# One list of steps for every engine, or a list of its own for each

### What is the reference?

```python
x = x + _L0_xattn_ref(_layernorm(x), ctx, W_fc, W_q, W_k, W_v, ...)    # "0":  16 heads
x = x + _L0_ffn_ref(_layernorm(x), select_weight, lora_update, ...)    # "0f": picks one of 8 low-rank updates for each row
x = x + _L1_xattn_ref(_layernorm(x), ctx, itok, W_kvc, W_dq, ...)      # "1":  16 heads, latent keys, rotary, window of 8
x = x + _L1_ffn_ref(_layernorm(x), ln1_w, kv_d_w, ..., router_b)       # "1f": causal attention, then 1 shared + 2 of 7 experts
x = x + _L2_xattn_ref(_layernorm(x), ctx, mask)                        # "2":  one head
x = x + _L2_ffn_ref(_layernorm(x), weight, bias)                       # "2f": one product with signs of a weight
x = x + _L3_xattn_ref(_layernorm(x), ctx, ctx, mask_if1, w_q, ...)     # "3":  32 heads in 8 groups
x = x + _L3_ffn_ref(_layernorm(x), w_fc, w_proj)                       # "3f": relu squared, ternary weights
```

### What was edited?

`ORDER` is replaced by four lists. `PE_ORDER` also sets the rings of PSUM banks; `DVE_ORDER` also sets the place of the two stores. The set of steps stays as it was, and for each engine the order of the two streams against each other is new; `prep` and `masks` steps move too. Some waits that the common order had implied are now written out. `WARM` is unchanged and goes with its jobs.

```diff
-ORDER = [
-    ('0 ask', 0), ('0 z', 0), ('0 zT', 0), ('0 ask', 1), ('0 sup', 0), ('0 ref', 0), ('0 k', 0), ('0 v', 0), ('0 q', 0),
-    ('0 ref rows', 0), ('0 z', 1), ('0 zT', 1), ('0 sup', 1), ('0 s', 0, 0), ('0 k', 1), ('0 ref', 1), ('masks', 0),
-    ('0 s', 0, 1), ('0 v', 1), ('0 q', 1), ('0 ref rows', 1), ('0 t', 0, 0), ('0 s', 1, 0), ('0 s', 1, 1), ('0 av', 0, 0),
...
-    ('prep out', 0), ('prep 3', 0), ('prep kr',), ('1 qc', 0), ('1 kv', 1), ('1 q', 0, 0), ('1 q', 0, 1), ('1 k', 0),
-    ('1 kv', 0), ('prep out', 1), ('1 qT', 0, 0), ('1 qT', 0, 1), ('0f pick', 1), ('1 k', 1), ('0f onehot', 1),
...
-]
+PE_ORDER = [
+    ('0 zT', 0), ('0 ref', 0), ('0 sup', 0), ('0 k', 0), ('0 q', 0), ('0 sup', 1), ('0 s', 0, 0), ('0 s', 0, 1),
+    ('0 zT', 1), ('0 ref rows', 0), ('0 k', 1), ('0 ref', 1), ('0 v', 1), ('0 q', 1), ('0 ref rows', 1), ('0 t', 0, 0),
+    ('0 s', 1, 0), ('0 s', 1, 1), ('0 v', 0), ('0 t', 0, 1), ('0 av', 0, 0), ('0 av', 0, 1), ('1 kv', 1), ('0 ao', 0, 0),
+    ('0 ao', 0, 1), ('0 t', 1, 0), ('0 t', 1, 1), ('0 av', 1, 0), ('0 av', 1, 1), ('0 ao', 1, 0), ('0f zT', 0),
+    ('0 ao', 1, 1), ('prep sel',), ('0f sel', 0), ('prep query',), ('1 kv', 0), ('0f zT', 1), ('0f onehot', 0),
+    ('0f sel', 1), ('0f mod', 0), ('prep sums',), ('prep kr',), ('prep out', 0), ('1 zT', 0), ('0f onehot', 1), ('1 k', 0),
...
+]
+DVE_ORDER = [
+    ('0 ask', 0), ('0 z', 0), ('0 k', 0), ('0 ask', 1), ('0 z', 1), ('0 s', 0, 0), ('0 k', 1), ('0 s', 0, 1),
+    ('0 s', 1, 0), ('0 s', 1, 1), ('0 ao', 0, 0), ('0 ao', 0, 1), ('0f ask', 0), ('0f z', 0), ('0f zT', 0), ('0 ao', 1, 0),
+    ('0 ao', 1, 1), ('0f ask', 1), ('0f gate', 0), ('0f z', 1), ('0f pick', 0), ('0f zT', 1), ('masks', 0), ('0f gate', 1),
+    ('1 ask', 0), ('0f pick', 1), ('1 z', 0), ('prep sums',), ('prep 3', 0), ('1 ask', 1), ('1 k', 0), ('1 z', 1),
...
+]
+ACT_ORDER = [
+    ('0 zT', 0), ('0 ref', 0), ('0 sup', 0), ('0 q', 0), ('0 sup', 1), ('0 zT', 1), ('0 ref rows', 0), ('0 ref', 1),
...
+    ('1 kv', 1), ('0 t', 1, 0), ('0 t', 1, 1), ('0 av', 1, 0), ('0 av', 1, 1), ('0f zT', 0), ('0f sel', 0), ('prep sel',),
+    ('prep sums',), ('0f gate', 0), ('0f zT', 1), ('prep query',), ('0f sel', 1), ('1 kv', 0), ('0f onehot', 0),
...
+]
+POOL_ORDER = [
+    ('0 ask', 0), ('0 ask', 1), ('0 z', 1), ('prep sel',), ('0 z', 0), ('0 ref rows', 0), ('masks', 1), ('0f ask', 0),
+    ('0 ref rows', 1), ('0f ask', 1), ('masks', 0), ('1 ask', 0), ('1 ask', 1), ('1f ask', 0), ('1f ask', 1),
...
+]
 def jobs(in_score):
-    for step in ORDER:
+    for step in PE_ORDER:
@@ sync
-            for name, *of in ORDER:
+            for name, *of in DVE_ORDER:
@@ gpsimd
-            for name, *of in ORDER:
+            for name, *of in POOL_ORDER:
@@ scalar
-            for name, *of in ORDER:
+            for name, *of in ACT_ORDER:
                 elif name == "0 ref":
+                    act.wait_ge(loaded["fc"], 16)
@@ tensor
-            for name, *of in ORDER:
+            for name, *of in PE_ORDER:
                 elif name == "0 v":
-                    done(rows_out(free_bank(name, s)[:, 0:WIDTH], tB[s], W0["v"], WIDTH), name, s)
+                    bank = free_bank(name, s)
+                    pe.wait_ge(loaded["w0"], 16)
+                    moved(pe, "0 sup", s)
+                    done(rows_out(bank[:, 0:WIDTH], tB[s], W0["v"], WIDTH), name, s)
                 elif name == "0 ref":
+                    pe.wait_ge(loaded["fc"], 16)
                 elif name == "0 q":
+                    pe.wait_ge(loaded["w0"], 16)
                 elif name == "0 ref rows":
-                    done(turn_rows(free_bank(name, s), tA[s]), name, s)
+                    bank = free_bank(name, s)
+                    moved(pe, "0 ref", s)
+                    done(turn_rows(bank, tA[s]), name, s)
```

More of the change, by code:

```diff
@@ L77, in columns @@
     return out
-ORDER = [
[5 rows of a table removed]
-    ('0f gate', 0), ('0f pick', 0), ('prep query',), ('0f ask', 1), ('0f onehot', 0), ('0f mod', 0), ('1 ask', 0),
[24 rows of a table removed]
-    ('3f out', 0), ('store', 0), ('3f out', 1), ('store', 1),
+PE_ORDER = [
[24 rows of a table added]
+]
+DVE_ORDER = [
[15 rows of a table added]
+    ('store', 0), ('store', 1),
+]
+ACT_ORDER = [
[17 rows of a table added]
+]
+POOL_ORDER = [
+    ('0 ask', 0), ('0 ask', 1), ('0 z', 1), ('prep sel',), ('0 z', 0), ('0 ref rows', 0), ('masks', 1), ('0f ask', 0),
+    ('0 ref rows', 1), ('0f ask', 1), ('masks', 0), ('1 ask', 0), ('1 ask', 1), ('1f ask', 0), ('1f ask', 1),
+    ('1f res', 0), ('1f h ask', 0), ('1f res', 1), ('1f h ask', 1), ('2 ask', 0), ('2f ask', 0), ('2f z', 0), ('2 ask', 1),
+    ('3 ask', 0), ('3 z', 0), ('2f ask', 1), ('2f z', 1), ('3 ask', 1), ('3f ask', 0), ('3 z', 1), ('3f ask', 1),
 ]
```

### What does the profiler show before the change?

One profiled execution on the slowest core, in us unless ns is written; L12 is line 12 of the kernel. 1 busy time (PEld: TensorE's weight loads), 2 busy tenths in 40 slices (PEclk: granted clock), 3 DMA queues, 4 the chain that ended last, 5 costly groups with the idle time before them and its releaser, 6 DMA issues.

```text
span 214.6 us, 3684 instructions; the slowest of 8 cores (209.6 to 214.6 us)
## 1 busy us (share of the span) xinstructions
PE 190.2 (89%) x1362; PEld 143.8 (67%) x1362; DVE 140.3 (65%) x335; ACT 77.3 (36%) x183; POOL 32.3 (15%) x66
## 2 busy tenths in 40 slices
PE   7576998988998999898889989989797899999885
PEld 7565786776576779897565775546695355567673
DVE  1131769689996699974739834785455789885331
ACT  0431145474452342244242552230614151456130
POOL 3108330129401000010100022001022220001100
PEclk9787699999999999999999999999999999999999
DMA  5957999998200000000000000000000000000001
GB/s 138 232 138 243 270 337 320 324 336 287 86 0 0 3 0 0 3 0 0 2 3 0 0 3 0 0 0 0 3 0 2 0 5 0 3 0 3 0 0 49
DMA packets 5745, 14.97 MB, mean 70 GB/s; under 512 B 2528, under 2 KB 4192, under 8 KB 5216
## 3 DMA queue, kind: packets, MB, share of 16 engines
q1 hardware_dynamic: 5440, 14.33, 22.3%
q10 hardware_dynamic: 288, 0.41, 0.6%
HBM read 14.47 MB, written 0.26 MB: 69 GB/s over the span
## 4 chain that ended last, share of the span: by engine, by line
PE 64%; DVE 15%; issue 8%; ACT 7%; POOL 3%; DMA 2%; DVEq 0%; POOLq 0%; ACTq 0%
PE general_psum L921 11%; PE general_psum L936 10%; PE score_psum L936 7%; PE general_psum L928 5%; PE general_psum L1198 3%; PE general_psum L1114 3%; PE score_psum L1085 3%; DVE peak L655 3%; PE score_psum L963 3%; PE general_psum L1127 3%; PE score_psum L951 3%; PE score_psum L1176 3%; PE score_psum L1060 2%; ACT big L455 2%; POOL rstd L392 2%
## 5 line engine op out<-in xcount | busy, mean ns | idle before, releaser
L655 DVE TENSOR_REDUCE peak<-score_psum 128x8 f32<-128x1024 f32 (+1 forms) x22 | 24.9, 1133 | 8.7 <-PE score_psum L963 6.5
L392 POOL TENSOR_TENSOR rstd<-var_eps,minus_half 128x1 f32<-128x1 f32 (+1 forms) x18 | 10.7, 592 | 127.2 <-DVE var_eps L627 127.2
L518 ACT ACTIVATE probs<-general_psum 128x512 f32<-128x512 f32 (+1 forms) x42 | 22.2, 580 | 21.1 <-PE general_psum L921 21.1
L921 PE MATMUL general_psum<-const,shifted 128*128 128x128 f32 x194 | 25.8, 276 | 1.6 <-DVE big L676 0.9
L657 DVE TENSOR_TENSOR shifted<-score_psum,peak 128x1024 f32<-128x1024 f32 (+1 forms) x22 | 25.1, 1139 | 1.2 <-PE general_psum L921 0.4
L921 PEld LDWEIGHTS general_psum<-const,shifted 128*128 128x128 f32 x194 | 21.5, 141 | 6.4 <-issue 4.2
L455 ACT ACTIVATE zT<-general_psum 128x256 f32<-128x256 f32 x20 | 7.7, 383 | 22.5 <-PE general_psum L921 18.9
L936 PE MATMUL score_psum<-wm,zT 128*128 128x512 f32 x32 | 14.5, 595 | 0.0
L455 ACT ACTIVATE big<-general_psum 128x512 f32<-128x512 f32 x16 | 8.8, 598 | 8.1 <-PE general_psum L921 8.1
L921 PE MATMUL general_psum<-const,z 128*128 128x128 f32 x28 | 5.7, 284 | 6.6 <-DVE z L637 6.4
L943 PE MATMUL general_psum<-ones 128*128 128x128 f32 x58 | 9.9, 327 | 1.0 <-POOL ones L377 1.0
(11 more groups left out here) (224 smaller groups left out, 366.6 us busy)
## 6 DMA issues: line engine op xcount, KB each, us to landing
wm<-in_wm SPq DMA_DIRECT2D x1, 3072.0 KB, 30.0
w1o<-in_w1o SPq DMA_DIRECT2D x1, 2560.0 KB, 19.0
w1q<-in_w1q SPq DMA_DIRECT2D x1, 1280.0 KB, 16.5
w3f<-in_w3f SPq DMA_DIRECT2D x1, 1280.0 KB, 17.0
w1f<-in_w1f SPq DMA_DIRECT2D x1, 840.0 KB, 21.4
w<-in_w SPq DMA_DIRECT2D x1, 832.0 KB, 29.3
w<-in_w SPq DMA_DIRECT2D x1, 768.0 KB, 9.4
rows<-in_rows SPq DMA_DIRECT2D x1, 652.0 KB, 11.9
```

The costliest lines, as they stand in the source:

```text
L392: G.tensor_tensor(rstd[s][:, 0:n], var_eps[s][:, 0:n], minus_half[:, 0:n], ALU.pow).then_inc(power_out[s], 1)
L518: S.activation(probs_of(s, layer, g, a)[:, 0:n], bank[:, 0:n], ACT.Exp, scale=EXP_SCALE[layer])\
L655: now(V.tensor_reduce(top, heads(bank[:, 0:n * P], n), X_AXIS, ALU.max))
L921: ins = T.transpose(bank[:, b * P:b * P + P], source[:, b * P:b * P + P], ident)
```

### How long did it take before?

| | before |
|---|---|
| measured, median of 3 | 216.11 us |
| span of the profiled execution (slowest core, core 3) | 214.6 us |
| spans of its 8 cores | 209.6 to 214.6 us |
| TensorE busy (PE) | 190.2 us, 89% |
| VectorE busy (DVE) | 140.3 us, 65% |
| ScalarE busy (ACT) | 77.3 us, 36% |
| GpSimd busy (POOL) | 32.3 us, 15% |
| chain that ended last | PE 64%, DVE 15%, issue 8%, ACT 7%, POOL 3%, DMA 2% |

### Did it help?

Change in run time: -3.5%.

| | before | after |
|---|---|---|
| measured median | 215.62 us (4 runs) | 208.81 us (4 runs) |
| ratio, with 95% interval | | 0.9652 (0.9587 to 0.9717) |
| profiled execution, span of the slowest core | 214.6 us | 205.5 us |
| spans of its 8 cores | 209.6 to 214.6 us | 203.1 to 205.5 us |
| PE / DVE / ACT / POOL busy on the slowest core | 190.2 / 140.3 / 77.3 / 32.3 us | 185.8 / 140.4 / 76.4 / 29.6 us |

What follows compares the result with a forecast made beforehand. TensorE was taken to set the time, busy for 190.2 of 214.6 us, so an order could win back only its 24 us of waiting and its clock loss: 216.1 - 6.2 - 1.5 + 0.7 = 209.1 us, range 204.5 to 213.5.

Steps and rivals of the forecast that it cites:

- The early gap: Layer 0's start: TensorE's 3.4 us gap goes, with some 2.8 us of clock loss; together 6.2 us gained.
- VectorE's four softmax passes: Layer 0's attention: score groups start earlier, so these successive passes end about 6 us earlier and carry the gain on.
- Both lie mostly in the first 30 us.: TensorE's 24 us of waiting and its loss at a lower clock were both placed mostly at the kernel's start.
- The stages behind layer 0: More even streams from 0f to 1, layer 3 work filling gaps of 1f and 2: 1.5 us gained.
- An order can win back only the waits and the clock.: Whole kernel: no product is removed, so only TensorE's 24 us of waiting and its low-clock loss are recoverable.
- Against it: A possible short wait for w1o near 43 us and ScalarE's sums ahead of stream 0's gate: 0.7 us back.
- The folding of w1o: Transfer issued at about 23 us, landing near 42, wanted near 43 us: may wait a little, within 0.7 us back.
- the two sums of absolute values: ScalarE takes them before stream 0's gate; their cost is counted within the 0.7 us back.
- The slow rival: Head-of-line wait opens a 4 us gap, 3 us clock loss; VectorE's ternary step holds stream 1: 218.5 us; slower: 0.07.
- the 0.8 us net claimed for the rest: Everything but the start's 6.2 us: 1.5 us gained behind layer 0, less 0.7 us given back.

### Why the total was forecast well and its parts were not

**Main cause.** The kernel gained most behind its first attention, not at its start. Layers are named by number here and their feed-forward parts with an f, and each core works on two sequences as streams 0 and 1. Stream 0's way from its normalisation in 0f to that in 1f takes 52.9 us on every core where it took 55.8 to 55.9, and all that lies behind the first attention together takes 5.2 us less, of 6.8 us in the measured median. With the attention of layer 0 put back into its old order and everything else new, 0f to 1f kept its 52.9 us on all eight cores; with layer 0 alone in the new order the kernel took 214.21 us, a ratio of 0.9965.

**The early gap, forecast at 6.2 us: the step that failed.** The prediction took the 3.4 us that TensorE waited for stream 1's first normalised rows, added 2.8 us of low clock behind it, and carried both to the end. It read them on the slowest core alone. Stream 1's rows kept TensorE waiting for 2.4 to 3.4 us on three of the eight cores and for 0 to 0.8 us on five; six cores reached 0f at 33.2 to 34.4 us, the other two at 36.9 and 38.2. After, the median core arrives at 33.5 instead of 33.8 us and the slowest at 34.4 instead of 38.2: 0.3 and 3.8 us. VectorE's four softmax passes, forecast to end 6 us earlier, ended at 31.9 instead of 35.9 us on the slowest core. The cause named was real. With GpSimd's power moved ahead of the step that waits for the bias rows, and nothing else, TensorE didn't wait and the next products ran at full price, but the kernel took 213.62 us, 0.7% less.

The gap's price is the clock behind it and not the wait. In the kernel before, core 5 and then core 7:

```profile
...
16.75 0.41 PE L921 MATMUL general_psum<-const,z 128*128 128x128 f32 x2 [2.42 <-DVE z L637]
...
19.05 1.16 PE L928 MATMUL general_psum<-tB,w 128*128 128x128 f32 x8
...
16.91 0.41 PE L921 MATMUL general_psum<-const,z 128*128 128x128 f32 x2 [2.91 <-DVE z L637]
...
20.39 2.08 PE L928 MATMUL general_psum<-tB,w 128*128 128x128 f32 x8
...
```

Core 5 waited 2.42 us, went on at full price and reached 0f at 33.5 us; core 7 went on 0.16 us later, at twice the price, and reached it at 36.9. So it went in all four traced kernels in which GpSimd takes the bias step first (before, and those with only later layers in the new order): the five cores of 32 that waited 2.75 to 3.52 us were granted 0.50 to 0.61 between 17 and 25 us and reached 0f at 36.5 to 39.9 us, and the 27 that waited 0 to 2.42 us read 1.00 there and arrived by 34.8. With stream 1's power first (the new kernel, GpSimd's swap alone, layer 0 alone) no traced core arrives after 35.5; only the kernel with one list for all engines is later, at 37 to 39 us. The slowest core sets the time, and in these traces it is such late cores that the change removes at the start.

And the new start has a cost of its own. TensorE begins with products of stream 0 that wait for rows and weights: 1.9 to 3.8 us before the first weights' products on the eight cores, where it was 0.8 to 3.6, and 0.87 us more before the third group on every core, where none waited there before. On the slowest core the granted clock reads 0.56 between 10 and 20 us.

**"Both lie mostly in the first 30 us."** The start of the sum was misread. The core that was read waited for 24.4 us in all, and its first 20 us hold 3.54 + 3.42 = 7.0 of them, the next 10 none:

```profile
0.00:10.00 10.00, 6.46 (x30) 5.97 (x31) 1.18 (x4) 1.67 (x2) 2.51 (x17) 0.92 0.73 180
10.00:20.00 10.00, 6.58 (x40) 5.99 (x39) 2.93 (x8) 2.92 (x9) 3.51 (x7) 0.84 0.58 173
...
```

Nor is TensorE 95% busy behind layer 0: it is from 3 to 3f (32.46 of 34.00 us on core 0), but 91% from 1f to its inner normalisation (31.02 of 34.00).

**The clock.** Low clock follows idle time of TensorE, as was argued, and it was seen again where no one had planned it: with only 0f and layer 1 reordered, TensorE stood for 2.94 us at 96 to 99 us and was then granted 0.50. But it also fell once without a wait above 0.6 us just before it (last section), so idle time is not the whole account. The Trainium skill, "TensorE: Matmul & The Clock Gate", Part 1, says that the throttled clock is the default state and activity releases it; this trace agrees for the start, where eight products take 2.08 us at 9.76 us and 1.06 us at 20.89 us on the new kernel's slowest core. What the prediction lacked is that the new order's own start would cost clock too.

**The stages behind layer 0, forecast at 1.5 us: 5.2 us.** The direction was right (streams more even from 0f to 1, fewer handoffs), the size was not. From 0f to 1f TensorE's idle time fell by 2.1 us and its busy time by 0.9 us, between two cores at a granted clock of 1.00. The idle part is a row of nine handoffs of 0.2 to 0.6 us each, of which four are left; the prediction looked at the few long waits and passed over these. What the 0.6 and 0.4 us of the two stretches from 1f to 3 are made of was not isolated.

**"An order can win back only the waits and the clock."** Also wrong. Behind the start, at a granted clock of 1.00 and with the same set of products, TensorE is busy for 188.65 - 28.73 = 159.9 us before (core 0) and 185.73 - 28.30 = 157.4 us after (core 5), and idle for 16.5 and 13.8 us. So nearly half of what those cores gained is busy time. The part that can be pointed at is in layer 3: sixteen small products of weights and values hold TensorE for 0.57 us from start to start of what follows, and two such groups in a row for 1.01 us, so each join saves 0.13 us; four transpositions back in one go take 0.44 us, two take 0.22 to 0.37. With only layers 3 and 3f in the new order, the stretch between stream 1's normalisations there fell from 28.0 to 26.4 us, 1.0 of it busy time; it holds three such joins of products, 0.4 us. The Trainium skill, "TensorEngine Tiling (Array Packing)", Key Properties, says that a change of tiling mode drains TensorE; these products are the ones with 32 columns of weights among others with 128, and the saving per join agrees, but no run here measures a change of mode by itself. Outside layer 3 the busy time was not isolated. An estimate for the 0.9 us from 0f to 1f: eight transpositions show 1.04 us and two show 0.38, which is 0.11 us for each and 0.16 us for the end of the last, and with five handoffs fewer five such ends, 0.8 us, are no longer exposed. That part would then go with the handoffs, and is not a saving of its own.

**Against it, forecast at 0.7 us back.** The folding of w1o didn't wait: the transfer had landed at 41.3 us and TensorE reads it from 46.9 us on (slowest core), and no wait of TensorE for a transfer stands behind the first 11 us on any core. What the two sums of absolute values cost by standing ahead of the gate was not isolated; the stretch that holds them is 3.0 us shorter. The slow rival, a gap of 4 us and 3 us of clock behind it, did not come: on no core is a wait behind the first 11 us longer than 1.3 us. Its terms added to the forecast give 216.1 us; the 2.4 us up to the 218.5 that were named have no term.

**Separate lists or only a better order?** Partly shown. With one list built around TensorE's new order the kernel took 231.51 us (ratio 1.0746), with waits of up to 3.0 us for VectorE's and 2.3 us for ScalarE's steps. TensorE's order alone is not the gain; it needs the others' freedom. Whether a better single list exists wasn't tried.

**Why the total fits.** The 6.2 us claimed for the start were 0.3 on the median core and 3.8 on the slowest of one execution; the 0.8 us net claimed for the rest were 5.2. In the profiled execution the slowest core went from 214.6 to 205.5 us, 3.8 us in the start and 5.3 behind. In the measured medians, which fell by 6.8 us, the 5.2 us leave 1.6 for the start, and layer 0's new order alone brought 1.0. The forecast of 209.1 us beside 208.81 measured is two errors that cancel, and so luck.

### What carries over to other kernels?

Read a start, or any stretch with transfers in it, on all cores before pricing it: the slowest core of one execution may have a gap and a low clock that six others have not. Price a gap by when the next mark is reached and not by its own length: here 2.4 us of waiting cost nothing at the next mark, and 2.9 us with a low clock behind them 3.3 us. Cut a long trace at marks that every version has (a small operation once per layer) and compare stretches: here they agree to 0.1 us between cores without a low clock while the cores' spans scatter by 2 to 5 us, and they show gains that the total hides because the next stretch gives them back. When steps are reordered, look at what stands between a product and the transposition of its normalised result: taking that filler away cost 2 us of waiting and up to 1 us of clock at once. And a busy TensorE is not at its floor: put groups of the same kind of small product side by side.

### What was not expected of the hardware?

A stretch may lengthen by one fixed step on some cores and not on others: from 3 to 3f it took 33.9 to 34.0 us on three cores and 35.2 to 35.3 on five, in the kernel with the GpSimd swap. The same step came on three cores with layer 0 alone new, on six with only 0f and layer 1 new and, from 32.8 to 34.1 us, on three with all but layer 0 new; on none before and none after. With the GpSimd swap the granted clock of core 3 reads 0.59 from 158 to 162 us:

```profile
...
150.00:158.00 8.00, 6.91 (x44) 5.76 (x42) 5.11 (x17) 2.68 (x8) 2.37 (x4) 1.00 0.00 1
158.00:162.00 4.00, 3.44 (x13) 2.61 (x12) 1.62 (x7) 1.04 (x3) 1.03 (x2) 0.59 0.00 0
...
```

TensorE was busy for 6.91 of the 8 us ahead of it, without a wait above 0.6 us. The same stretch kept its 34 us on the other three cores, which run the same instructions; why the clock fell on five and not on three was not found. It costs 1.3 us each time.
